# A gated cross-attention and expert layer: three normalisations moved from Pool to ScalarE, one weight split from VectorE to Pool

**Profiler page.** The page is one execution under the profiler, slowest core; times in us unless marked ns, Lnnn a source line. Parts: engine busy times, 40 slices in busy tenths (PEclk is TensorE's granted clock), DMA queues, the critical chain, the costliest instruction groups (busy, mean ns, idle before and its releaser), DMA issues.

```text
span 402.8 us, 7948 instructions
## 1 busy us (share of the span) xinstructions
PE 351.3 (87%) x2134; PEld 262.0 (65%) x2155; DVE 218.4 (54%) x588; ACT 147.3 (37%) x296; POOL 198.4 (49%) x283
## 2 busy tenths in 40 slices
PE   3769999999998877976899949999999999999940
PEld 3448898888987766863556536666666666666630
DVE  1845667766759977651778614444444444444420
ACT  1132554444554342311633304443343334434410
POOL 7726467485865858764158743333333333333330
PEclk9975999999999998555999969999999999999995
DMA  7973474958658485442147543333343333333226
GB/s 202 284 134 109 139 213 129 266 151 254 191 154 251 120 247 144 159 158 79 26 93 178 146 88 44 55 59 57 54 56 58 58 52 52 52 52 52 39 29 218
DMA packets 43833, 49.40 MB, mean 123 GB/s; under 512 B 9628, under 2 KB 34563, under 8 KB 43779
## 3 DMA queue, kind: packets, MB, share of 16 engines
q0 software_dynamic: 15728, 21.96, 26.3%
q1 hardware_dynamic: 27723, 27.09, 23.8%
q10 hardware_dynamic: 360, 0.08, 0.2%
HBM read 36.15 MB, written 15.06 MB: 127 GB/s over the span
## 4 chain that ended last, share of the span: by engine, by line
PE 52%; DMA 22%; POOL 11%; issue 6%; DVE 4%; SPq 1%; ACT 1%; POOLq 0%; DVEq 0%; ACTq 0%
PE score_banks L938 8%; PE score_banks L944 7%; PE score_banks L940 6%; DMA wh_sb<-in_L_ffn_W_dram 5%; DMA accumulator<-probsT,ids 5%; DMA w_piece<-in_L_ffn_W_dram 5%; PE bank L913 5%; POOL sorted_rows L484 4%; PE bank L938 3%; PE bank L940 3%; PE bank L944 3%; PE bank L963 3%; PE bank L878 3%; POOL low_area L510 2%; DMA values_by_head<-low_area 2%
## 5 line engine op out<-in xcount | busy, mean ns | idle before, releaser
L493 POOL DMA_INDIRECT accumulator<-probsT,ids x39 | 61.1, 1566 | 123.2 <-ACT probsT L752 116.3
L1311 DVE TENSOR_TENSOR small_area<-bank,hTh 128x512 bf16<-128x512 f32 x39 | 26.9, 691 | 83.1 <-ACT hTh L743 83.1
L938 PE MATMUL score_banks<-wh_sb,xTh 128*128 x156 | 57.2, 448 | 1.3 <-DVE small_area L1299 1.3
L717 ACT COPY probsT<-bank 128x512 f32<-128x512 f32 (+1 forms) x50 | 28.8, 576 | 72.3 <-PE bank L894 54.2
L913 PEld LDWEIGHTS bank<-vblock,probsT 128*128 128x128 f32 x320 | 46.1, 214 | 4.1 <-DVE vblock L1076 2.3
L944 PE MATMUL score_banks<-wh_sb,small_area 128*128 x156 | 48.6, 392 | 0.0
L913 PE MATMUL bank<-vblock,probsT 128*128 128x34 f32 (+1 forms) x320 | 45.7, 288 | 2.2 <-DVE vblock L1076 2.1
L940 PE MATMUL score_banks<-low_area,xTh 128*128 x136 | 43.6, 391 | 1.5 <-issue 0.2
L484 POOL DMA_INDIRECT sorted_rows<-rows,slot x32 | 32.9, 1029 | 12.4 <-issue 7.8
L752 ACT ACTIVATE probsT<-bank,weight 128x256 f32<-128x256 f32 x39 | 18.5, 474 | 54.2 <-DMA accumulator<-probsT,ids 23.9
L740 ACT ACTIVATE wqo_sb<-score_banks 128x512 f32<-128x512 f32 x39 | 23.3, 597 | 31.0 <-PE score_banks L944 31.0
(11 more groups left out here) (167 smaller groups left out, 644.8 us busy)
## 6 DMA issues: line engine op xcount, KB each, us to landing
wh_sb<-in_L_ffn_W_dram POOLq DMA_DIRECT2D x24, 512.0 KB, 6.5
w_piece<-in_L_ffn_W_dram SPq DMA_DIRECT2D x48, 256.0 KB, 3.5
probs<-sorted_rows SPq DMA_DIRECT2D x39, 130.0 KB, 2.1
accumulator<-rows SPq DMA_DIRECT2D x16, 128.0 KB, 2.4
rows<-in_x_dram SPq DMA_DIRECT2D x2, 896.0 KB, 7.5
sorted_rows<-w_piece SPq DMA_DIRECT2D x9, 130.0 KB
accumulator<-probsT,ids POOLq DMA_INDIRECT x39, 3.8
sorted_rows<-rows,slot POOLq DMA_INDIRECT x32, 3.5
```

The source lines that it names most:

```text
L493: pool.indirect_dma_start(out=acc, out_offset=bass.IndirectOffsetOnAxis(ap=ids[:, j:j + 1].bitcast(U32), axis=0), in_=y_sb[j % 2], in_offs ...
L717: act.copy(probsT[:, c0:c1, :].rearrange("p k n -> p (k n)"), bank_p[(3 * other + g) % 2][:, (c0 - 4 * g) * P:(c1 - 4 * g) * P]).then_inc( ...
L938: pe.matmul(psum, high[:, k, :], wh_sb[:, bass.ds(e, 1), c, n:n + width], start=k == 0, stop=False)
L1311: dve.tensor_tensor(hTl.rearrange("p k n -> p (k n)"), hT_psum, hTh.rearrange("p k n -> p (k n)").bitcast(F32), ALU.subtract).then_inc(hTl ...
```

**Timings so far.**

| | before |
|---|---|
| runs, us | 405.57, 402.38, 406.56 (median 405.57) |
| span of the profiled execution, us (none of the three times is marked as its own) | 402.8 |
| mean granted TensorE clock, share of full speed | 0.921 |
| TensorE matmul busy | 351.3 us, 87% |
| VectorE busy | 218.4 us, 54% |
| Pool busy | 198.4 us, 49% |
| ScalarE busy | 147.3 us, 37% |

**Computes.**

```python
def _layernorm(x, axis=-1, eps=1e-05):
    m = jnp.mean(x, axis=axis, keepdims=True)
    v = jnp.var(x, axis=axis, keepdims=True)
    return (x - m) / jnp.sqrt(v + eps)
...
x = x + jnp.tanh(g_xattn[0]) * _L0_xattn_ref(_layernorm(x, axis=-1), ctx_1024, ctx_1024, ...)
x = x + jnp.tanh(g_ffn[0]) * _L0_ffn_ref(_layernorm(x, axis=-1), Wg, W1, W2, W3)
# in _L0_ffn_ref: top 2 of 8 experts by x @ Wg, softmax of the two, and for each expert e
#   u = x @ W1[e];  v = x @ W2[e];  h = u * sigmoid(u) * v;  y = h @ W3[e]
```

**Change tried.** ScalarE applies the two norms and keeps the rows (`activation` with a scale and a shift per partition) for the steps in which they stood in Pool's stream, except the rows of the last five tiles, which Pool still keeps, and the first two tiles of `normalise_x`. Pool still computes scale and shift. Pool splits weight pieces 1 and 2 in steps 2 to 15; VectorE splits piece 0 only there, and all three in steps 16 and 17 as before. ScalarE's six looped attention steps are written out.

```diff
             def residual(t):
 
+                pool.wait_ge(xn_ready, t + 1)
                 pool.tensor_tensor(x1[:, t, :], x_sb[:, t, :], bo_sb[:, :], ALU.add).then_inc(residual_ready, 1)
 
             def normalise_x1(t):
...
-                pool.wait_ge(rstd2_ready, 3 * t + 3)
-
-                if t >= 1:
-                    pool.wait_ge(probsT_in_psum, chunk_groups(t + 2, 2))
-                pool.tensor_scalar(xg[:, :], x1[:, t, :], rstd2[:, t:t + 1], shift2[:, t:t + 1],
-                                   ALU.mult, ALU.add).then_inc(xg_ready, 1)
 
             def keep_rows(t):
 
                 pool.wait_ge(acc_written, 16 * (t + 1))
+                pool.wait_ge(xg_ready, t + 1)
...
             def split_low(t):
 
-                e, at = (t - SPLIT[0]) // 2, t % 2 * 3 + 2
+                e = (t - SPLIT[0]) // 2
                 pool.wait_ge(w_high_loaded, 16 * 3 * (e + 1))
-                pool.wait_ge(w_piece_loaded[2], (t - SPLIT[0] + 1) * 16)
-                pool.tensor_tensor(wl_sb[:, e, at, :], w_piece[:, 2, :], wh_sb[:, e, at, :].bitcast(F32),
-                                   ALU.subtract).then_inc(w_low_ready[2], 1)
+                for k in (1, 2):
+                    at = t % 2 * 3 + k
+                    pool.wait_ge(w_piece_loaded[k], (t - SPLIT[0] + 1) * 16)
+                    pool.tensor_tensor(wl_sb[:, e, at, :], w_piece[:, k, :], wh_sb[:, e, at, :].bitcast(F32),
+                                       ALU.subtract).then_inc(w_low_ready[k], 1)
...
-                        if 4 <= t < TT + 4 and t not in late:
+                        if TT <= t < TT + 4 and t not in late:
                             keep_rows(t - 4)
...
-                        if t + 2 < TT:
-                            normalise_x(t + 2)
                         if SPLIT[0] <= t < TT:
                             split_low(t)
...
+            def normalise_x(t):
+                act.wait_ge(xn_scale_ready, 4 * (2 if t % B == 0 else 3) if isinstance(t, int) else 12)
+                act.wait_ge(xnT_in_psum, t)
+                act.activation(xn, x_sb[:, bass.ds(t, 1), :].rearrange("p o d -> p (o d)"), ACT.Identity,
+                               scale=rstd1[:, bass.ds(t, 1)], bias=shift1[:, bass.ds(t, 1)]).then_inc(xn_ready, 1)
+
+            def normalise_x1(t):
+                act.wait_ge(rstd2_ready, 3 * t + 3)
+                if not isinstance(t, int) or t >= 1:
+                    act.wait_ge(probsT_in_psum, chunk_groups(t + 2, 2))
+                act.activation(xg[:, :], x1[:, bass.ds(t, 1), :].rearrange("p o d -> p (o d)"), ACT.Identity,
+                               scale=rstd2[:, bass.ds(t, 1)], bias=shift2[:, bass.ds(t, 1)]).then_inc(xg_ready, 1)
+
+            def keep_rows(t):
+                act.wait_ge(acc_written, 16 * (t + 1))
+                act.activation(rows[:, bass.ds(t, 1), 0:D].rearrange("p o d -> p (o d)"),
+                               x1[:, bass.ds(t, 1), :].rearrange("p o d -> p (o d)"), ACT.Identity,
+                               scale=rstd2[:, bass.ds(t, 1)], bias=shift2[:, bass.ds(t, 1)]).then_inc(rows_kept, 1)
+
             def attention_step(t, parity, pair):
                 other = 1 - parity
                 for g in range(3):
+                    if g == 1 and middle(t, 3, TT + 3):
+                        normalise_x1(t - 3)
                     if g == 1 and middle(t, 2, TT + 2):
                         act.wait_ge(oT_in_psum, t - 1)
                         act.copy(oT.rearrange("p k n -> p (k n)"), bank_o[:, 0:D]).then_inc(oT_ready, 1)
                     if g == 1 and middle(t, 0, TT - 1):
                         evacuate_xnT(t + 1, other)
+                        if middle(t, 0, TT - 2):
+                            normalise_x(t + 2)
...
                 if middle(t, 0, TT - 1):
                     bias_q(t + 1)
+                if middle(t, 4, TT - 1):
+                    keep_rows(t - 4)
...
                 elif what == "loop A":
-                    run_steps(act, attention_step, *at)
+                    for t in range(*at):
+                        attention_step(t, t % 2, t // 2)
...
-                if middle(t, *SPLIT) and not split_first:
-                    split_low(t, parity, pair, 1)
```

**After the run.** Run time went up by 1.4%.

| | before | after |
|---|---|---|
| runs, us | 405.57, 402.38, 406.56, 404.49 | 407.55, 412.07, 412.05, 408.89 |
| median, us | 405.03 | 410.47 |
| ratio after / before, 95% interval | | 1.014 (1.0091 to 1.0188) |
| span of the profiled execution, us | 402.8 | 405.8 (the run of 407.55) |
| mean granted TensorE clock | 0.921 | 0.927 |

The kernel got slower by 1.4%: inside the predicted range, but beyond the one per cent within which the prediction thought it most likely to stay. The profiled execution is the shortest of the four, so the trace shows 3.0 us of the 5.4 us between the medians. Ratios leave out executions in a slower state, medians here are of all runs, so a ratio need not equal that of the medians beside it.

A forecast was written before the change was run, and what follows sets the result against it. The prediction took TensorE's steps and, from about 70 us, an equally long loop of Pool and transfers (16.7 us a pair) as the bound; 405.6 + 4 - 2 gave about 407.5 us, range 399.5 to 413.0.

The forecast's parts named there:

- the forecast's +4 us: Attention stage, loop of Pool and weight transfers from about 70 us: net loss summed over four or five pairs of steps.
- ScalarE's in-order waits: Strongest way to slower: with the second split, the full 1.8 us in each of five pairs, 414 us; slower 0.33.
- about +0.9 us a pair: Pool and transfer loop, each pair of steps: 1.3 (split) + 0.5 (later query projection) - 0.2 - 0.7 (VectorE's split).
- the second split ahead of the scale and shift: Pool, each pair: another weight-piece split of 1.3 us before the tile's scale and shift, whenever Pool had waited for a transfer.
- a norm of 0.4 us on ScalarE: Normalisation feeding TensorE's transposes: ScalarE needs some 0.4 us for it, going by a 256-column copy of 389 ns.
- VectorE's gain of 2 us: Around 130 to 146 us, where VectorE is the limit: its removed splits give back some 2 us.
- "about zero" from the later 2.64 us wait for Pool: TensorE's later wait, after a late piece and Pool's scatters: it stays; longer split and departing normalisation net about zero.

**Why the prediction was right in its range and wrong in its reasons.**

The forecast was 407.5 us, within one per cent of before, in a range of 399.5 to 413.0; measured were 410.5 us and a ratio of 1.014 (1.0091 to 1.0188), slower. The main cause is one that it did not name. ScalarE works through its stream in order, and two of the norms that moved there sit badly in it: the first norm of tile 3, which comes early in the stream and whose scale comes late, held up copies that TensorE needed, and the second norm of tile 15 was itself held up by expert work ahead of it. With these two back on Pool and all else of the change in place the ratio was 0.9976. That the range held 410.5 us is luck: the forecast's +4 us was to come from a steady loop that lost nothing measurable. The prediction did have ScalarE's in-order waits among the ways to slower, but in each of five steady pairs of steps, where the runs show no loss.

- **Missed: the first norm of tile 3.** In step 1 its scale is ready only at 34.9 us; ScalarE stood 7.82 us, with copies of probabilities behind it that TensorE needed (TensorE waited 2.36 us), and the scores of step 2 came 2.86 us later, counted from the point at which VectorE began to lay out the masked values. In all three traced kernels with this norm on ScalarE they start 10.40 us behind that point, in the four with it on Pool 7.33 to 7.66 us. With that one norm back on Pool the ratio fell from 1.014 to 1.0053; that one norm moved in the old kernel made it 1.0061 (1.0024 to 1.0098). The prediction worked out a steady pair of steps and never looked at the step in which the pipeline fills. The Trainium skill ("TensorE: Matmul & The Clock Gate", "Architectural detail: the array is 16× 32×32, not 1× 128×128") has ScalarE's queue as strict first in, first out; the trace agrees: nothing ran on ScalarE from 27.1 to 34.95 us, though TensorE had written the input of the next copies by 32.0 us.
- **Missed: the second norm of tile 15.** On ScalarE it stands behind the first expert tile's activation and the second tile's copy, ran at 191.76 us after its scale had been ready at 186.0, and TensorE waited 1.05 us. With this norm and tile 3's back on Pool the ratio was 0.9976 (0.9946 to 1.0006), as good as before the change. The trace shows 1.05 us for it; against tile 3's norm alone on Pool it is 0.77% by the ratios and 0.3% by the medians, so how much it costs beyond the wait that the trace shows stays open.

ScalarE after, 176 to 205 us:

```profile
189.90 0.60 ACT L761 ACTIVATE wqo_sb<-score_banks 128x512 f32<-128x512 f32 x1 [3.59 <-PE score_banks L966]
191.50 0.37 ACT L753 CAST xTh<-bank 128x256 fp32r<-128x256 f32 x1 [0.99 <-PE bank L949]
191.76 0.60 ACT L709 ACTIVATE xg<-rows,shift,rstd 128x256 f32<-128x256 f32 x1
```

- **Wrong: "about +0.9 us a pair, over four or five pairs +4 us".** A pair is two steps, in which one expert's weights come in. From step 4 to step 12, four pairs, the trace after takes 68.55 us where before it was 68.10: +0.45 in all, less than traces of kernels with the same splits differ (67.66 to 69.06 us in the three with tile 3's norm back on Pool). The step that failed is the second split ahead of the scale and shift: it was to delay them by 1.3 us a pair. Pool's part of the loop did grow, from 6.33 us (first split to the next weight load) to 7.71:

Pool before, around one pair:

```profile
86.31 2.26 POOL L502 DMA_DIRECT2D wh_sb<-in_L_ffn_W_dram  x3
...
96.98 1.59 POOL L510 TENSOR_TENSOR low_area<-w_piece,wh_sb 128x512 bf16<-128x512 f32 x1 [4.05 <-DMA w_piece<-in_L_ffn_W_dram]
98.53 0.18 POOL L463 TENSOR_TENSOR var<-mv,eps 128x1 f32<-128x1 f32 x1
...
103.31 2.26 POOL L502 DMA_DIRECT2D wh_sb<-in_L_ffn_W_dram  x3
```

Pool after, the same pair:

```profile
89.83 2.26 POOL L498 DMA_DIRECT2D wh_sb<-in_L_ffn_W_dram  x3
...
99.04 2.95 POOL L508 TENSOR_TENSOR low_area<-w_piece,wh_sb 128x512 bf16<-128x512 f32 x2 [4.33 <-DMA w_piece<-in_L_ffn_W_dram]
101.94 0.19 POOL L464 TENSOR_TENSOR var<-mv,eps 128x1 f32<-128x1 f32 x1
...
106.75 2.27 POOL L498 DMA_DIRECT2D wh_sb<-in_L_ffn_W_dram  x3
```

But from a load call to the next split went 9.21 us where it had been 10.67, so this pair took 16.9 us (17.0 before); three pairs in a row, from load call to load call, took 51.82 us after and 51.52 before. The work on the scale (the `var` rows) began 12.11 us behind the load call after and 12.22 before in this pair, on the mean of three pairs 12.38 us in both: the second split fell into time in which Pool had been waiting. The first of the two splits is of piece 1, which is fetched ahead of piece 2, for which alone Pool waited before; that this is why it could begin sooner is an argument from these rows, no run tested it. With the second split still on Pool and only the norms of tiles 3 and 15 put back, no loss is left.

- **Mis-sized: a norm of 0.4 us on ScalarE.** The mean of one is 0.60 us, against the 0.39 us of the copy from which it was taken. By the Trainium skill ("ScalarE: Activation LUTs", "What ACT_TABLE_LOAD costs") an activation with two per-partition operands takes an estimated 280 + 93 + 0.833 x 256 = 586 ns; the trace agrees with 601 ns. In the steady steps ScalarE had room for it: from 40 to 120 us it was busy 47.0 of 80 us (39.6 before).
- **Mis-sized: VectorE's gain of 2 us.** The prediction expected that from taking splits off VectorE between 130 and 146 us. From step 12 to step 14 the time went from 19.32 to 18.34 us: 0.98 us. That the removed splits made it isn't shown: with the split of piece 1 back on VectorE these steps took 18.33 us in the one trace taken.
- **Right in the sum, wrong in the parts: "about zero" from the later 2.64 us wait for Pool.** From step 14 to the first expert tile the two traces differ by 0.85 us in favour of the change (42.39 and 41.54 us), and putting the norms of tiles 11 to 14 back on Pool brought nothing beyond tile 15's. But the wait was to stay, and in the trace it shrank to 0.51 us; the one before it, for VectorE, shrank from 2.56 to 2.10 us. TensorE's granted clock did not hold for that: behind the 2.10 us wait it was 0.50 of full speed (1.2 of 2.4 GHz) from 150 to 155 us, where before it had been 1.00, then 1.00 from 160 to 165 us, and 0.50 again from 170 to 185 us (before: 0.50 from 160 to 185).

**What to carry to other kernels.**

An operation moved to a less busy engine brings its wait with it, and on an engine that works in order everything behind it waits as well; so ask of each instance, the first and the last ones above all, when its inputs are ready and what stands behind it. Busy shares (ScalarE 37% before) and a steady step don't show that: fill and drain steps have to be read one by one. If only two instances of thirty come at a bad time, leave those two where they were.

**What the runs showed of the hardware.**

VectorE's split of a piece (two inputs from the on-chip memory) took 0.69 us when Pool was not splitting and 1.27 to 1.64 us when Pool's split had begun 0.17 to 0.54 us before it, as happens after the change in every second step. VectorE after, 70 to 125 us, and Pool's row of the same time:

```profile
73.42 0.69 DVE L1176 TENSOR_TENSOR low_area<-w_piece,wh_sb 128x512 bf16<-128x512 f32 x1
...
82.16 1.64 DVE L1176 TENSOR_TENSOR low_area<-w_piece,wh_sb 128x512 f32 x1 [0.39 <-DMA wh_sb<-in_L_ffn_W_dram]
81.99 2.94 POOL L508 TENSOR_TENSOR low_area<-w_piece,wh_sb 128x512 bf16<-128x512 f32 x2 [5.02 <-DMA wh_sb<-in_L_ffn_W_dram]
```

In all four such steps VectorE's split ended 0.54 to 0.55 us behind Pool's first one. Pool's two splits took 2.94 or 2.95 us then, against 2.51 us alone: the first 1.27 us as when alone, the second, begun while VectorE was still at its own, 1.72 us. In the kernel before, VectorE began first and Pool second, and there VectorE kept its 0.67 us and Pool's split took 1.45 to 1.76 us instead of 1.28: it was the later one that was longer.

```profile
113.78 0.67 DVE L1156 TENSOR_TENSOR low_area<-w_piece,wh_sb 128x512 f32 x1
113.83 1.76 POOL L510 TENSOR_TENSOR low_area<-w_piece,wh_sb 128x512 bf16<-128x512 f32 x1 [3.89 <-DMA wh_sb<-in_L_ffn_W_dram]
```

The Trainium skill ("SBUF — State Buffer", "Who interferes with whom") says that a VectorE instruction with two SBUF inputs contends with a GpSimd instruction that reads SBUF; the trace agrees, with up to 0.95 us on VectorE.
